# A block with linear attention and a ternary feed-forward on eight cores: feed-forward first, no transposed weights in DRAM, keys and values as seven half-size products

**Profiler page.** One profiled execution on the slowest core, in us unless ns is written; L12 is line 12 of the kernel. 1 busy time (PEld: TensorE's weight loads), 2 busy tenths in 40 slices (PEclk: granted clock), 3 DMA queues, 4 the chain that ended last, 5 costly groups with the idle time before them and its releaser, 6 DMA issues.

```text
span 8246.6 us, 66654 instructions; the slowest of 8 cores (8136.2 to 8246.6 us)
## 1 busy us (share of the span) xinstructions
PE 5452.8 (66%) x22772; PEld 2226.8 (27%) x22772; DVE 2519.2 (31%) x2933; ACT 986.7 (12%) x2733; POOL 197.3 (2%) x260
## 2 busy tenths in 40 slices
PE   3232233666666666666666848888877668998888
PEld 1000001222222222222222313333333223333333
DVE  7234324333333333333333161111122431111113
ACT  3011011111111111111111001010100000110000
POOL 0000000000000000000000000000001000000001
PEclk9555556777777777777777969999999867787888
DMA  4122112222222222222222603222257312222236
GB/s 82 36 54 56 40 45 58 46 48 49 49 48 46 46 46 46 46 46 46 46 46 41 115 8 69 59 64 59 58 107 133 65 36 51 47 59 51 49 63 137
DMA packets 1236007, 474.21 MB, mean 58 GB/s; under 512 B 1000032, under 2 KB 1196768, under 8 KB 1235680
## 3 DMA queue, kind: packets, MB, share of 16 engines
q1 hardware_dynamic: 750304, 276.97, 13.7%
q0 software_dynamic: 219136, 125.85, 11.3%
q10 hardware_dynamic: 266240, 67.13, 3.9%
HBM read 511.81 MB, written 75.50 MB: 71 GB/s over the span
## 4 chain that ended last, share of the span: by engine, by line
PE 53%; DVE 17%; DMA 12%; DVEq 11%; issue 4%; ACT 2%; ACTq 0%; POOL 0%; SPq 0%; POOLq 0%
PE ps_kv L659 17%; DVEq L51 10%; PE ps_fp L982 6%; PE ps_fp L984 6%; PE ps_fc L960 6%; PE ps_fc L961 6%; DMA xf<-xT 5%; DVE trat L79 4%; DMA wph<-wpT 3%; DVE ffnr L79 2%; PE ps_ms L967 2%; DMA wkf<-wqT 1%; PE ps_sx L482 1%; DVE nrm L102 1%; PE ps_sxx L484 1%
## 5 line engine op out<-in xcount | busy, mean ns | idle before, releaser
L353 PE MATMUL ps_ta<-idnb,tw1n 128*128 128x128 bf16 x1024 | 269.8, 263 | 1322.1 <-DVE tw1n L85 1099.7
L982 PE MATMUL ps_fp<-gh,w2r 128*128 128x512 bf16 x2048 | 841.7, 411 | 212.0 <-DVE ffnr L79 212.0
L960 PE MATMUL ps_fc<-xnh,w1r 128*128 128x512 bf16 x2048 | 836.8, 409 | 14.8 <-DMA w1r<-w1s 14.8
L984 PE MATMUL ps_fp<-gl,w2r 128*128 128x512 bf16 x2048 | 842.4, 411 | 0.0
L961 PE MATMUL ps_fc<-xnl,w1r 128*128 128x512 bf16 x2048 | 836.6, 408 | 0.0
L79 DVE TENSOR_TENSOR ffnr<-ffnr,ps_fp 128x512 f32<-128x512 f32 x256 | 176.0, 688 | 1225.8 <-PE ps_fp L984 1213.3
L353 PEld LDWEIGHTS ps_ta<-idnb,tw1n 128*128 128x128 bf16 x1024 | 106.7, 104 | 1487.6 <-issue 1487.6
L659 PE MATMUL ps_kv<-xnh,wkh 128*128 128x512 bf16 x1024 | 332.6, 409 | 233.1 <-DVE wkl L79 233.1
L64 ACT COPY tw1t<-ps_ta 128x128 bf16<-128x128 bf16 x1024 | 272.4, 266 | 1358.8 <-PE ps_tb L353 1085.6
L79 DVE TENSOR_TENSOR gl<-ggf,gh 128x512 bf16<-128x512 f32 x128 | 88.6, 692 | 920.1 <-ACT gg L96 920.1
L982 PEld LDWEIGHTS ps_fp<-gh,w2r 128*128 128x128 bf16 x2048 | 212.3, 104 | 549.8 <-issue 427.8
(11 more groups left out here) (120 smaller groups left out, 6552.5 us busy)
## 6 DMA issues: line engine op xcount, KB each, us to landing
w1r<-w1s SPq DMA_DIRECT2D x128, 512.0 KB, 4.1
w2r<-w2s ACTq DMA_DIRECT2D x256, 256.0 KB, 3.8
twb<-wfn POOLq DMA_DIRECT2D x64, 512.0 KB, 6.1
w1s<-tw1t SPq DMA_DIRECT2D x64, 512.0 KB, 3.8
xf<-xT SPq DMA_DIRECT2D x128, 256.0 KB, 3.0
wkf<-wqT SPq DMA_DIRECT2D x32, 1024.0 KB, 7.2
twb<-w2n POOLq DMA_DIRECT2D x64, 512.0 KB, 5.3
w2s<-tw1t SPq DMA_DIRECT2D x64, 512.0 KB, 3.8
```

Source lines behind the costliest of these rows:

```text
L353: e.transpose(pst[:, 0:128], tw1n[i % 2][:, t * 128:(t + 1) * 128], idnb[:]).then_inc(s_tpm.sem, 1)
L960: e.matmul(ps_fc[m % 4][:], w, xhk, start=(kc == 0), stop=False)
L982: e.matmul(psf[:], w, gh[:, gsl], start=(khl == 0), stop=False)
L984: ins = e.matmul(psf[:], w, gl[:, gsl], start=False, stop=(khl == 7))
```

**Timings so far.**

- time, median of 3: 8274.26 us (8053.31 to 8542.11)
- span of the profiled execution, slowest of 8 cores: 8246.6 us (the cores: 8136.2 to 8246.6)
- busy: PE, VectorE, ScalarE, GpSimd: 66%, 31%, 12%, 2% of the span
- granted TensorE clock, slices 1 / 2 to 7 / 8 to 22 / 25 to 31 / 34 to 40 of 40: 0.9 / 0.5-0.6 / 0.7 / 0.9 / 0.7-0.8
- chain that ended last: PE, VectorE, DMA, VectorE's queue: 53%, 17%, 12%, 11%
- DMA: 474.21 MB, mean 58 GB/s

**Task.**

```python
xn = _layernorm(x)                                  # x: 4 x 2048 x 2048, float32
qkv = xn @ w_qkv.T                                  # 2048 -> 3 * 2048, 64 heads of 32
q, k = relu(q), relu(k)
vk = einsum('bhen,bhdn->bhed', pad_ones(v), k)      # sum over all 2048 tokens
out = einsum('bhed,bhdn->bhen', vk, q)
out = out[:, :, :-1] / (out[:, :, -1:] + 1e-15)
attn = out @ w_proj.T + b_proj
# feed-forward: 2048 -> 8192 -> 2048; each weight becomes -s, 0 or s, with s the
# mean absolute value (bfloat16) of its group of 64
h = square(relu(xn @ ternary(W_fc).T))
ffn = rms_norm(h) @ ternary(W_proj).T
y = x + attn + ffn
```

**Patch.** It is a new program. The layernorm works on 128 tokens a time with tokens on partitions and transposes the result on TensorE; the feed-forward on all 1024 own tokens starts once the first 512 are ready. The host lays W_fc and W_proj out so that the input dimension is on partitions already, and a ternary group of 64 lies on 4 (up) or 8 (down) neighbouring partitions times 16 or 8 positions: VectorE adds over positions, a float32 matmul with a 0/1 matrix adds over partitions and spreads the sum, and the ternary weight, held in SBUF alone, is used once for both halves of the tokens. It goes in 128 units (8 chunks of 1024 hidden columns, 8 up and 8 down units each), four units ahead of TensorE. The sums of the down units are added up in DRAM by accumulating stores. The layernorm of the other 1024 tokens and the operands for the keys and values (GpSimd) run beside it. Keys and values become the seven-product form of a 2 x 2 block product (tokens by input halves, input by output halves): 28 products in three parts of 1024 tokens x 1024 inputs x 512 columns each, with the normalised tokens stationary. Queries and projection hold 1024 tokens per weight. Counted by 128 x 128 x 512 matmuls: feed-forward 8192 before and after; keys and values 6144, now 5376; queries and projection 3072 both.

```diff
-                        for pi, (wo, xlo) in enumerate([(wh, 0), (wh, 1), (wl, 0)]):
-                            xsrc = [(xnh, xnl), (xnph, xnpl)][th][xlo]
-                            for s in range(2):
-                                ins = e.matmul(ps_kv[:, s * 512:(s + 1) * 512], wo,
...
-    for tb in range(NTB):
-        t0 = tb * TBW
...
-                em.tt(trat[:].rearrange("p (g o) -> p g o", o=64),
-                      twb[b].rearrange("p (g o) -> p g o", o=64), rb,
-                      ALU.mult).then_inc(s_tv.sem, 1)
-                em.ts(tga[:], trat[:], 0.5, ALU.is_gt)
-                em.stt(tga[:], trat[:], -0.5, tga[:], ALU.is_ge, ALU.add)
...
-                    e.transpose(pst[:, 0:128],
-                                tw1n[i % 2][:, t * 128:(t + 1) * 128],
-                                idnb[:]).then_inc(s_tpm.sem, 1)
...
-                e.dma_start(out=tern_dst(tern_blocks[i]).rearrange("t p q -> p t q"),
-                            in_=tw1t[:]).then_inc(s_tw[i % 2].sem, 16)
...
+KV_X = [0, 1, 5, 6, 3, 4, 7]
+KV_C = {1: 0, 4: 0, 5: 1, 6: 1}
+NPROD = 28
...
+            for m in range(2 * NPROD):
+                n, blk = divmod(m, 2)
+                if m == 0:
+                    e.wait_ge(s_trn, NUNIT)
+                elif m == 1:
+                    e.wait_ge(s_dn, 32 * NCH)
+                elif m >= 3:
+                    e.wait_ge(s_kvp, 4 * (m - 2))
+                e.dma_start(out=xo[m % 3][:].rearrange("p k h t -> p (k h t)"),
+                            in_=xop[blk, KV_X[n % 7], :, :, :, :].rearrange("p k h t -> p (k h t)")
+                            ).then_inc(s_xl[m % 3], 16)
...
+            def accumulate(k):
+                o, th = divmod(k % 32, 2)
+                e.wait_ge(s_dne, k + 1)
+                if k < 32:
+                    e.dma_start(out=acc[o, th, :, :], in_=stg[k % 4][:]).then_inc(s_acc[k % 4], 16)
+                else:
+                    e.dma_start(out=acc[o, th, :, :], in_=stg[k % 4][:],
+                                accum_op=ALU.add).then_inc(s_acc[k % 4], 16)
...
+            def sums(b):
...
+                for f, o in ((f0, 0), (f1, 2), (f2, 3), (f3, 1)):
+                    e.tensor_tensor(f[:], src[:, o, 0, :], src[:, o, 1, :], ALU.add).then_inc(s_pl, 1)
...
+            def group_sums(u):
+                if u >= NUNIT:
+                    return
+                e.wait_ge(s_red, u + 1)
+                if u >= 1:
+                    e.wait_ge(s_trn, u)
+                a, n = quarters(u)
+                e.matmul(pb[5][:, 0:n], ct[:, 0 if is_up(u) else 1, :], s1[u % 2][:, 0:n],
+                         start=True, stop=True).then_inc(s_bs, 1)
...
+            def up(n):
+                c, i, th = UP[n]
+                u = 16 * c + i
+                e.wait_ge(s_trn, u + 1)
+                e.wait_ge(s_lnl, 16 * (th + 1))
+                if n >= 3:
+                    e.wait_ge(s_upe, n - 2)
+                w = trn[u % RT][:].rearrange("p (k t) -> p k t", k=16)
+                t = slice(512 * th, 512 * th + 512)
+                for k in range(16):
+                    e.matmul(pb[n % 3][:], w[:, k, :], xnh[:, k, t], start=(k == 0), stop=False)
+                    r = e.matmul(pb[n % 3][:], w[:, k, :], xnl[:, k, t], start=False, stop=(k == 15))
+                r.then_inc(s_up, 1)
...
+            def down(k):
+                c, r32 = divmod(k, 32)
+                o, th = divmod(r32, 2)
+                u = 16 * c + 8 + o // 2
+                e.wait_ge(s_trn, u + 1)
+                if k >= 2:
+                    e.wait_ge(s_dne, k - 1)
+                w = trn[u % RT][:].rearrange("p (k t) -> p k t", k=8)
+                t = slice(512 * th, 512 * th + 512)
+                for j in range(8):
+                    if r32 == 0:
+                        e.wait_ge(s_lo, 16 * c + (2 * j + 2 if c else 16))
+                    lhs = w[:, j, 128 * (o % 2):128 * (o % 2) + 128]
+                    e.matmul(pb[3 + k % 2][:], lhs, hh[:, j, t], start=(j == 0), stop=False)
+                    r = e.matmul(pb[3 + k % 2][:], lhs, hl[:, j, t], start=False, stop=(j == 7))
+                r.then_inc(s_dn, 1)
...
+            for u in range(4, NUNIT):
+                group_sums(u + 4)
+                if is_up(u):
+                    for n in up_groups(u):
+                        up(n)
+                else:
+                    for k in range(4):
+                        down(32 * (u // 16) + 4 * (u % 16 - 8) + k)
+                        if k in (0, 2) and u in LNP:
+                            transposes(LNP[u], range(k, k + 2))
...
+            done = 0
+            for tt in range(NTT):
+                p, idx, blk, i = kv_tile(tt)
+                n, m = 7 * p + idx, tt // 4
+                if i == 0:
+                    e.wait_ge(s_xl[m % 3], 16 * (m // 3 + 1))
+                    if blk == 0:
+                        e.wait_ge(s_wop, 4 * (n + 1))
+                if tt >= 4:
+                    e.wait_ge(s_kve, tt - 3)
+                x, w = xo[m % 3], wo[n % 2]
+                for k in range(8):
+                    a = slice(128 * i, 128 * i + 128)
+                    e.matmul(pb[tt % 4][:], x[:, k, 0, a], w[:, 0, k, :], start=(k == 0), stop=False)
+                    e.matmul(pb[tt % 4][:], x[:, k, 0, a], w[:, 1, k, :], start=False, stop=False)
+                    r = e.matmul(pb[tt % 4][:], x[:, k, 1, a], w[:, 0, k, :], start=False, stop=(k == 7))
+                r.then_inc(s_kvp, 1)
+                while done < len(CTILES) and CTILES[done] <= tt - 2:
+                    vk(done)
+                    done += 1
...
+            for f in range(64):
+                o, th = divmod(f, 2)
+                if f == 32:
+                    attend(31)
+                    e.wait_ge(s_al, 32)
+                if th == 0:
+                    e.wait_ge(s_wqs, o + 1)
+                if f >= 3:
+                    e.wait_ge(s_qe, f - 2)
+                w = wqo[o % 2]
+                xh, xl = (xqh, xql) if f < 32 else (ath, atl)
+                t = slice(512 * th, 512 * th + 512)
+                if f < 3:
+                    e.wait_ge(s_kve, NTT - 3 + f)
+                for k in range(16):
+                    e.matmul(pb[f % 3][:], w[:, 0, k, :], xh[:, k, t], start=(k == 0), stop=False)
+                    e.matmul(pb[f % 3][:], w[:, 1, k, :], xh[:, k, t], start=False, stop=False)
+                    r = e.matmul(pb[f % 3][:], w[:, 0, k, :], xl[:, k, t], start=False, stop=(k == 15))
+                r.then_inc(s_qp, 1)
+                if f == 0:
+                    while done < len(CTILES):
...
+            def reduce(u):
+                if u >= NUNIT:
+                    return
+                a, n = quarters(u)
+                e.wait_ge(s_raw[u % RR], 16 * (u // RR + 1))
+                if u >= 2:
+                    e.wait_ge(s_bs, u - 1)
+                e.tensor_reduce(s1[u % 2][:, 0:n], raw[u % RR][:].rearrange("p (k t) -> p t k", k=a),
+                                AXX, ALU.add, apply_absolute_value=True).then_inc(s_red, 1)
...
+            def ternary(u, between=None):
+                if u >= NUNIT:
+                    if between:
+                        between()
+                    return
+                a, n = quarters(u)
+                def v(t):
+                    return t[:].rearrange("p (k t) -> p k t", k=a)
+                def bc(t):
+                    return t[:, 0:n].rearrange("p (o t) -> p o t", o=1).broadcast_to([128, a, n])
+                w = v(raw[u % RR])
+                e.wait_ge(s_bs, u + 1)
+                e.tensor_scalar(sc[:, 0:n], pb[5][:, 0:n], 1.0 / 64.0, 1e-8, ALU.mult, ALU.max)
+                e.drain()
+                e.tensor_scalar(hf[:, 0:n], sc[:, 0:n], 0.5, None, ALU.mult)
+                e.tensor_scalar(nh[:, 0:n], sc[:, 0:n], -0.5, None, ALU.mult)
+                e.drain()
+                e.tensor_tensor(v(pos), w, bc(hf), ALU.is_gt)
+                e.tensor_tensor(v(neg), w, bc(nh), ALU.is_lt).then_inc(s_rf, 1)
+                if between:
+                    between()
+                e.drain()
+                e.tensor_tensor(pos[:], pos[:], neg[:], ALU.subtract)
+                e.drain()
+                if u >= RT:
+                    v0 = u - RT
+                    if is_up(v0):
+                        e.wait_ge(s_up, max(up_groups(v0)) + 1)
+                    else:
+                        e.wait_ge(s_dn, 32 * (v0 // 16) + 4 * (v0 % 16 - 8) + 4)
+                e.tensor_tensor(v(trn[u % RT]), v(pos), bc(sc), ALU.mult).then_inc(s_trn, 1)
...
+            for u in range(NUNIT):
+                if u < 4:
+                    ns = [4 + u]
+                else:
+                    ns = up_groups(u) if is_up(u) else []
+                if u in LNP:
+                    stats(LNP[u])
+                    scale(LNP[u])
+                reduce(u + 5)
+                if len(ns) == 2:
```

(273 more changed lines are left out.)

1650 lines of the change are left out of this document (581 added, 1069 removed).

**Forecast.** TensorE was to bound the kernel throughout, at a slow core's clock near 0.80: matmuls about 4680 us, plus 140 transposes and group sums, 100 start, 80 turns and end, 50 feed-forward waits, about 5050 us; range 4550 to 5600.

**After the run.** Faster: a run takes 45.6% less time than it did.

| | before | after |
|---|---|---|
| time, median of 4 runs each | 8394.58 us (8053.31 to 8542.11) | 4520.37 us (4375.55 to 4665.19) |
| ratio of the shorter times of each | | 0.5436, 95% interval 0.54 to 0.5473 |
| span of the profiled execution | 8246.6 us | 4385.7 us |

In some executions of either kernel cores have a lower clock than in others: the two longer ones after (4653 and 4665 us) did, and so did the profiled one before (8246.6 us, where the shortest took 8053), while the profiled one after (4385.7 us, all cores within 1.1%) did not.

The account below looks back on a forecast made before the run.

Parts of the forecast that it names:

- TensorE binds throughout: Whole new kernel: TensorE sets the pace in every stage, with about 17,030 matmuls left on it.
- The clock of 0.80: All TensorE matmuls: a slow core's clock stays near 0.80, so 17,030 matmuls at 0.27 to 0.28 us take about 4680 us.
- The other terms: Beside the matmuls: transposes and group sums 140 us, start 100, turns between stages and end 80, feed-forward waits 50.
- the layernorm's transposes and the group sums: On TensorE: 256 float32 layernorm transposes at up to 0.375 us and 128 group sums add about 140 us.
- VectorE as the close second: Feed-forward: VectorE needs 13 to 16 us a unit against TensorE's 17.5 to 18 at 0.80; it binds at full clock.
- the removed ternary transposes: On TensorE: the change removes 2048 ternary transposes with their store and reload; no separate time given.
- Accumulating stores as the danger: Down units: 256 accumulating stores of 256 KB could pace them at 18 us each, adding 3500 us, ending near 8550.

**Why the direction and the mechanism were right, and the clock was not.**

**The main cause.** The kernel became 3861 us shorter from trace to trace (8246.6 to 4385.7), and 3678 between the shortest times measured (8053 and 4376), because the ternary weights and the layernorm, for which TensorE used to wait in turns, are now made beside the feed-forward's matmuls, so that TensorE is kept busy there, at a mean clock of 0.96. The two stages ahead of the old kernel's first queries, at 0.61 and 0.74, took 4579 us; what stands in their place takes 1320 (71 until the feed-forward's first matmul, 31 for the turn to the keys and values, 1218 for those). Taking 120 of the 128 ternary blocks out of the old kernel alone made those two stages 1573 us shorter, and putting the ternary turns back into the new one alone made it 1416 us longer. In both, more was at stake than the waits: the clock of the old keys and values rose from 0.74 to 0.89, that of the new feed-forward fell from 0.96 to 0.80.

The rest of the 3861 us is read from the traces and was not tried by itself, but for one part. 956 us are the old layernorm stage without those blocks (1027 us, against the 71 us that are not hidden now). 730 us are the keys and values without the ternary turns (1979 us, against 1249 with the turn ahead of them), of which a run with one product more gives 164 to the seven products. 601 us are the feed-forward, queries, attention and projection, and 175 of them come with the clock of 0.79 that the old kernel's second 512 tokens had in the trace, where the first had 0.93.

**TensorE binds throughout: right for two stages of three.** In the feed-forward and the keys and values PE is busy for 92 to 99% of the time from 500 us on, but for the turn of 31 us between them. With VectorE's ternary work taken out the new kernel lost only 103 us of 4386; with 768 matmuls more in the keys and values that stage took 164 us more, 0.214 us for each. For queries and projection it failed: TensorE waited 201 us for split weight tiles there. VectorE makes a tile's low half (2.29 us), and in the queries ScalarE its high half too (1.90 us), only behind the results of the tile before it, while TensorE stands still: 10.9 us a tile in the queries, where a step of the attention stands ahead of the halves, and 4.15 in the projection. With the loads and splits of all tiles but two taken away the stage fell from 1015 to 738 us. The prediction priced this stage by its matmuls alone, 3276 at 0.275 us or some 900 us, and its waits at nothing.

**The clock of 0.80: wrong, and the largest term.** The prediction took 0.275 us for each of 17,030 matmuls, 4680 us, because core 7 had 0.80 through its second old feed-forward. In the new kernel the clock is 0.96 in the feed-forward, 0.99 in the keys and values and 0.86 behind them; at the 0.2157 us of the stretch at 1.00 the same matmuls are worth 3673 us. The term was 1007 us too large. The profile had the better number: 0.99 in the first feed-forward of that same core, and 0.94 on another core in the second. What the runs show of the low clocks is gaps: behind a wait the rows stand at 0.50 (1.2 GHz) and return to 1.00 (2.4 GHz) some microseconds into the matmuls; gaps put into the new feed-forward brought its mean to 0.80, and the last stage without its waits came to 0.98. That theory does not cover the flat 0.80 of the old second feed-forward, which is between the two levels; its cause stays open. The work itself does not bring it: in the same trace cores 0, 1, 4 and 5 had 0.93 to 0.94 there, and with 120 ternary blocks left out the second 512 tokens ran at 0.92 where core 7 had had 0.79. The Trainium skill (TensorE: Matmul & The Clock Gate, Part 1) tells of a peak-current limit at 13/16 of the full clock, 0.81, for dense matmuls on all cores; cores 6 and 7 in the old second feed-forward (0.80) fit that, while the new kernel, denser, had 1.00 on all eight cores from 1500 to 2000 us. Budgeted by that page, 17,030 matmuls would be estimated at 4520 us (3673 over 13/16), more than the whole 4386 measured; the measurement decides.

**The other terms: 370 us forecast, 713 measured.** 4386 less 3673 us leaves 713 for starts, waits, small matmuls and low clocks. Some 280 of them are the waits of the last stage with their clock, 103 VectorE in the feed-forward, 71 the start, 31 the turn to the keys and values, and some 120 the layernorm's transposes and the group sums (busy time 49.0 and 70.5 us), for which the prediction had 140; the remaining 110 are not divided further. So two errors partly cancelled, 1007 us too much and some 343 too little, and the time came out 664 us below the 5050 forecast, with the median of 4520 just below the low end of the range, 4550.

**VectorE as the close second: priced too high, and it did not bind at full clock.** A unit was priced at five passes of 2.29 us and small ones, 13 to 16 us, and VectorE was to set the pace once the clock was high, which was the reason for the low end of the range. Measured were four passes of 1.3 to 1.6 us and a reduction of 3.67; with the small passes and the low halves VectorE was busy for 774 us over the 64 units from 500 to 1500 us, 12 us a unit, against 13.8 us for 64 matmuls at 0.2157. From 1500 to 2122 us, at clock 1.00, TensorE was busy for 617 of 622 us. The old passes were of forms that ran at 2.29 us, the new ones have all-bfloat16 operands; the Trainium skill (VectorE: DVE Perf Modes, the perf-mode tier table) has two-input passes twice as fast in bfloat16 as in float32, and the traces agree: 1.225 us for one pass of 2048 from 1600 to 1950 us, against 2.292 for the old one with a float32 operand. The reduction now steps over 128 or 256 elements between neighbours, and takes 3.67 us where the old one, without such steps, took 2.28; that the steps are the reason was not tried.

**Fewer products and no transposes.** The prediction put the removed ternary transposes first. Seven products instead of eight save 164 us by the run with one product more. The transposes and their copies are part of the 1573 us above, and their share was not tried: in that run the waits for VectorE's blocks fell from 1100 to 55 us, which leaves an estimated 530 us for the transposes, the copies and the clock together, less what the layernorm's wait for its squares grew by (279 to 538 us).

**Accumulating stores as the danger: did not come.** They landed 5.6 us after issue (median of 224 accumulating and 32 plain ones), and ScalarE waited 79 us for them in all.

**What to carry to other kernels.**

Ask of each stage what TensorE waits for, and move that work beside a stage where TensorE has enough to do; the gain can be more than the waits, because the matmuls behind a wait ran at half the clock here (0.50) for some microseconds. Price dense matmuls at the pace of the densest stretch in the trace, and give the slower core as a bound, not as the likeliest case. Where two traces are compared, set work that did not change against itself first: here 175 us of the difference were the clock of such a stretch. After such a move look again at the stages that were not changed in kind: here the split of the query and projection weights, 136 us of waits before among more than a thousand, is with 201 us the largest wait left.

**What was not expected of the hardware.**

Some of VectorE's passes take longer while GpSimd computes more. Three groups, first in the middle stretch of the new kernel (500 to 1500 us, GpSimd busy for 52% of it), then after GpSimd's sums for the keys and values were done (1600 to 1950 us, 28%): the reduction with one input, the low half of the squares with two inputs in SBUF, the on-chip memory, and a small pass with one input (busy us, mean ns, idle before):

```profile
L657 DVE TENSOR_REDUCE s<-raw 128x256 f32<-128x2048 bf16 (+1 forms) x64 | 234.8, 3669 | 140.4 <-DMA raw<-w1d 97.7 <-DMA raw<-w2d 42.6
...
L700 DVE TENSOR_TENSOR hl<-gt,hh 128x512 bf16<-128x512 f32 x63 | 69.5, 1103 | 61.0 <-ACT hh L970 61.0
L678 DVE TENSOR_SCALAR hf<-sc 128x128 bf16<-128x128 bf16 (+1 forms) x63 | 66.5, 1055 | 4.8
```

```profile
L657 DVE TENSOR_REDUCE s<-raw 128x128 f32<-128x2048 bf16 (+1 forms) x24 | 88.0, 3668 | 52.8 <-DMA raw<-w1d 49.5 <-DMA raw<-w2d 3.3
...
L700 DVE TENSOR_TENSOR hl<-gt,hh 128x512 bf16<-128x512 f32 x23 | 15.9, 689 | 40.2 <-ACT hh L970 40.2
...
L678 DVE TENSOR_SCALAR hf<-sc 128x128 bf16<-128x128 bf16 (+1 forms) x24 | 4.9, 206 | 1.8
```

The low half took 1.10 us against 0.69, the small pass 1.06 against 0.21; the reduction took 3.67 us in both stretches. The Trainium skill (SBUF — State Buffer, Who interferes with whom) says that a VectorE instruction with two SBUF inputs contends with a GpSimd instruction that reads SBUF, and that a reduction doesn't; this trace agrees. The small pass shows that one input does not spare every pass. It fits that some 90 of the 103 us that VectorE's ternary work costs lie between 500 and 1500 us; a run without GpSimd's work in that stretch was not made.
